# Another order of the first transfers, weights laid out by the host, and a new order of steps in a fused mixture-of-experts and attention kernel

### What does this kernel compute?

```python
# 1. gated MLPs: a shared one, and per sequence the 2 of 8 chosen by the router
rw = softmax(cond_8);  w, sel = top_k(rw, 2);  w = w / w.sum()
mlp(x, g, u, d) = (gelu_tanh(x @ g) * (x @ u)) @ d          # 128 -> 512 -> 128
c = mlp(x, shared) + sum_k w[b, k] * mlp(x, skill[sel[b, k]])
# 2. encoder with softmax-kernel (linear) attention, 16 heads of 64
q, k, v = c @ Wq, c @ Wk, c @ Wv
kf = exp(k @ proj.T * dn - diag(k) - max over all of k @ proj.T * dn) + eps   # qf: row maximum
attn = (qf @ (kf.T @ v)) / (qf @ sum(kf))
o1 = layernorm(c + attn @ Wo);  e = layernorm(o1 + elu(o1 @ W1 + b1) @ W2 + b2)
x = x + e
# 3. a 128x128 map per sequence
t = x @ sum_g(cond_8[b, g] * weight[g] * mask).T + bias
# 4. experts: 2 of 8 for each of the first 512 tokens by given indices, 128 -> 512 -> 128, exact gelu
x = x + sum_k expert_weight * (gelu(t @ w1[e]) @ w2[e]) + bias
```

### What does the change do?

The router logits move from the second place of SyncE's queue to the first of ScalarE's; behind them come the first 128 of 512 columns of the shared gate and up weights (64 KB each, before: 256 columns). The other 384 columns go to SyncE's queue behind the first half of x, and the second raw block waits for them. The host lays out the weights that were read in four, eight or sixteen rows of 512 B per partition so that each partition reads one contiguous piece. All four step lists are new; the steps are the same. Among the moves: the warming of the exponential's table goes from ahead of the first `k_exp` to among the last expert steps, the routing goes ahead of the split of x on VectorE, and GpSimd's last weight split goes behind all `k_proj` steps.

```diff
 "tensor"
-        c_in 0-3, c_out 0, c_in 4, c_out 1-2, c_in 5-6, c_out 3-4, c_in 7, c_out 5, c_in 8, fold_vo 0-1, c_out 6,
+        c_in 0-2, c_out 0, c_in 3, c_out 1, c_in 4, c_out 2, c_in 5, c_out 3, c_in 6, fold_vo 0, c_out 4, c_in 7-8,
...
-        c_out 19, y_tok 0, c_in 23, c_out 20-21, fold_m 2-3, c_out 22-23, k_proj 0-7, k_max 0, y_tok 1, k_max 1,
+        c_out 16-17, c_in 20-21, c_out 18-19, c_in 22-23, c_out 20, y_tok 0, c_out 21-23, k_proj 0-3, fold_m 2-3,
+        k_proj 4-7, k_max 0, y_tok 1, k_max 1, q_proj 0-3, ks 0, g 0, kvo 0, q_tr 0, q_proj 4, q_tr 1, attn 0, q_tr 2,
...
 "scalar"
-        router 0, c_in 0, w_split 0-1, c_in 1, h_split 0, d_split 0, h_split 1, c_in 2, h_split 2, d_split 1, c_in 3-4,
+        router 0, c_in 0, w_split 0, d_split 0, w_split 1, h_split 0, c_in 1, h_split 1, c_in 2, h_split 2, d_split 1,
...
-        k_proj 1-2, w_split 12, k_proj 3, w_split 13, k_proj 4-7, exp_table 0, k_exp 0, q_proj 0, k_exp 1-2, q_proj 1,
+        c_in 22-23, h_split 22-23, w_split 13, k_proj 0, y 1, k_proj 1-3, fold_m 2-3, k_proj 4-7, k_exp 0-1, q_proj 0,
...
+        w1 7, elu 6-7, w_split 21, f_in 22-23, exp_table 0, f_in 24-31""",
 "vector"
-        x_split 0, router 0, route 0, c_in 0, w_split 0, c_in 1, h_split 0-1, c_in 2, x_split 1, h_split 2, c_in 3-4,
+        router 0, route 0, x_split 0, w_split 0, c_in 0, h_split 0, c_in 1, h_split 1, c_in 2, x_split 1, h_split 2,
...
 "gpsimd"
-        w_split 10, d_split 4, w_split 11, k_proj 0-1, y 1, w_split 12, k_proj 2-3, w_split 13, k_proj 4-7, k_sum 0,
+        w_split 11-12, y 0-1, k_proj 0-7, w_split 13, k_sum 0, q_proj 0-2, q_exp 0, q_proj 3, q_exp 1-3, k_sum 1,
...
 SyncE's queue
-                sp.dma_start(dst.rearrange("p (c d) -> p c d", c=C), src).then_inc(arrived, 16)
+                sp.dma_start(dst, src).then_inc(arrived, 16)
...
             sp.dma_start(xT[:, 0:S], t["xT"][:, 0:S]).then_inc(d_x[0], 16)
-            sp.dma_start(lg[:, :, :], t["cond_8"].rearrange("(o b) e -> o b e", o=1).broadcast_to([P, B, E])).then_inc(d_lg, 16)
-            load_second(0, rows(t["shared_down"]))
+            sp.dma_start(stage[0][:, P:FF], t["gate_rest"]).then_inc(d_st[0], 16)
+            sp.dma_start(stage[1][:, P:FF], t["up_rest"]).then_inc(d_st[1], 16)
+            load_second(0, t["shared_down"])
...
-            sp.dma_start(wkT, t["wkT"].rearrange("(a p) d -> p a d", p=P)).then_inc(d_fold, 16)
+            for w, name in ((wvT, "wvT"), (wo, "wo"), (wqT, "wqT"), (wkT, "wkT")):
+                sp.dma_start(w.rearrange("p a d -> p (a d)"), t[name]).then_inc(d_fold, 16)
...
 ScalarE's queue
-            act.dma_start(stage[0][:, 0:RAW * P], t["shared_gate"][:, 0:RAW * P]).then_inc(d_g0, 16)
-            act.dma_start(stage[1][:, 0:RAW * P], t["shared_up"][:, 0:RAW * P]).then_inc(d_u0, 16)
-            act.dma_start(stage[0][:, RAW * P:FF], t["shared_gate"][:, RAW * P:FF]).then_inc(d_st[0], 16)
-            act.dma_start(stage[1][:, RAW * P:FF], t["shared_up"][:, RAW * P:FF]).then_inc(d_st[1], 16)
+            act.dma_start(lg[:, :, :], t["cond_8"].rearrange("(o b) e -> o b e", o=1).broadcast_to([P, B, E])).then_inc(d_lg, 16)
+            act.dma_start(stage[0][:, 0:P], t["gate_first"]).then_inc(d_g0, 16)
+            act.dma_start(stage[1][:, 0:P], t["up_first"]).then_inc(d_u0, 16)
...
 TensorE, c_in
-                        pe.wait_ge(d_g0, 16)
+                        pe.wait_ge(*((d_st[0], 16) if i else (d_g0, 16)))
...
-                        pe.wait_ge(d_u0, 16)
+                        pe.wait_ge(*((d_st[1], 16) if i else (d_u0, 16)))
...
 the host
+    def flat(w, p):
+        w = w.reshape(w.shape[:-2] + (w.shape[-2] // p, p, w.shape[-1]))
+        w = np.swapaxes(w, -3, -2)
+        return np.ascontiguousarray(w).reshape(w.shape[:-2] + (w.shape[-2] * w.shape[-1],))
```

More of the change, by code:

```diff
@@ L77 @@
     "tensor": """
-        c_in 0-3, c_out 0, c_in 4, c_out 1-2, c_in 5-6, c_out 3-4, c_in 7, c_out 5, c_in 8, fold_vo 0-1, c_out 6,
-        c_in 9, fold_vo 2, c_out 7, c_in 10-11, fold_vo 3, c_out 8-9, c_in 12-13, c_out 10-11, c_in 14, c_out 12,
-        fold_m 0, c_in 15-16, c_out 13-14, c_in 17-18, c_out 15-16, fold_m 1, c_in 19-20, c_out 17-18, c_in 21-22,
-        c_out 19, y_tok 0, c_in 23, c_out 20-21, fold_m 2-3, c_out 22-23, k_proj 0-7, k_max 0, y_tok 1, k_max 1,
-        q_proj 0-3, ks 0, g 0, kvo 0, q_tr 0, q_proj 4, q_tr 1, attn 0, q_tr 2, attn 1, q_tr 3, attn 2, ks 1, attn 3,
@@ L83 @@
[L83 to L87, removed]
@@ L88 @@
-        f_out 25, f_in 29, f_out 26, f_in 30-31, f_out 27, ln_norm 3, f_out 28-31""",
-    "scalar": """
-        router 0, c_in 0, w_split 0-1, c_in 1, h_split 0, d_split 0, h_split 1, c_in 2, h_split 2, d_split 1, c_in 3-4,
[L91 to L95, removed]
-        k_proj 1-2, w_split 12, k_proj 3, w_split 13, k_proj 4-7, exp_table 0, k_exp 0, q_proj 0, k_exp 1-2, q_proj 1,
[L97 to L101, removed]
@@ L102 @@
-    "vector": """
-        x_split 0, router 0, route 0, c_in 0, w_split 0, c_in 1, h_split 0-1, c_in 2, x_split 1, h_split 2, c_in 3-4,
[L104 to L113, removed]
@@ new lines @@
+        c_in 0-2, c_out 0, c_in 3, c_out 1, c_in 4, c_out 2, c_in 5, c_out 3, c_in 6, fold_vo 0, c_out 4, c_in 7-8,
+        c_out 5, c_in 9, c_out 6-7, c_in 10-11, fold_vo 1, c_out 8-9, c_in 12-13, c_out 10, fold_vo 2, c_out 11,
+        c_in 14-15, c_out 12-13, fold_m 0, c_in 16, c_out 14, c_in 17, fold_vo 3, c_in 18, c_out 15, c_in 19, fold_m 1,
+        c_out 16-17, c_in 20-21, c_out 18-19, c_in 22-23, c_out 20, y_tok 0, c_out 21-23, k_proj 0-3, fold_m 2-3,
+        k_proj 4-7, k_max 0, y_tok 1, k_max 1, q_proj 0-3, ks 0, g 0, kvo 0, q_tr 0, q_proj 4, q_tr 1, attn 0, q_tr 2,
@@ new lines @@
+        attn 1, q_tr 3, attn 2, ks 1, attn 3, g 1, ln_norm 0, w1 0-3, q_tr 4, q_proj 5, w2 0-3, q_proj 6, ln_norm 1,
+        q_proj 7, c2 0, f_in 0-1, kvo 1, f_in 2-3, f_out 0, f_in 4, f_out 1, f_in 5, f_out 2-3, f_in 6-7, f_out 4-5,
+        q_tr 5, f_in 8-9, f_out 6-9, f_in 10, q_tr 6, f_in 11, attn 4-5, q_tr 7, attn 6-7, f_in 12-13, f_out 10-11,
+        f_in 14, f_out 12-13, f_in 15, f_out 14, f_in 16, ln_norm 2, f_out 15, f_in 17-18, f_out 16, f_in 19, w1 4,
+        f_in 20, f_out 17, f_in 21, w1 5-7, f_in 22, f_out 18-21, f_in 23, w2 4-7, f_out 22, f_in 24-25, f_out 23,
@@ new lines @@
+        f_in 26, f_out 24, f_in 27, f_out 25, f_in 28-29, ln_norm 3, f_out 26, f_in 30-31, f_out 27-31""",
+    "scalar": """
+        router 0, c_in 0, w_split 0, d_split 0, w_split 1, h_split 0, c_in 1, h_split 1, c_in 2, h_split 2, d_split 1,
+        c_in 3, h_split 3, c_in 4, h_split 4, w_split 2-3, c_in 5-6, h_split 5-6, c_in 7, h_split 7, c_in 8, w_split 4,
+        c_in 9, h_split 8, fold_vo 0, h_split 9, d_split 2, c_in 10, w_split 5, c_in 11, h_split 10-11, w_split 6,
+        c_in 12-13, h_split 12, w_split 7, h_split 13, c_in 14, fold_vo 1, c_in 15, fold_vo 2, h_split 14, w_split 8-9,
+        h_split 15, w_split 10, c_in 16, h_split 16, c_in 17, w_split 11, d_split 3, h_split 17, c_in 18, fold_vo 3,
+        c_in 19, fold_m 0, h_split 18, y 0, fold_m 1, h_split 19, w_split 12, c_in 20-21, d_split 4, h_split 20-21,
+        c_in 22-23, h_split 22-23, w_split 13, k_proj 0, y 1, k_proj 1-3, fold_m 2-3, k_proj 4-7, k_exp 0-1, q_proj 0,
+        k_exp 2, q_proj 1, k_exp 3, q_proj 2-3, q_exp 0, k_exp 4, q_exp 1, k_exp 5, g 0, k_exp 6, q_exp 2-3, kvo 0,
+        q_tr 0, q_proj 4, q_tr 1-2, k_exp 7, q_tr 3, q_exp 4, g 1, w1 0-1, elu 0, w1 2-3, elu 1-3, q_proj 5, q_exp 5,
+        w_split 14-16, q_proj 6-7, q_exp 6, f_in 0, q_tr 4, w_split 17, f_in 1-2, kvo 1, f_in 3-7, w_split 18-20,
+        q_tr 5, f_in 8-9, q_exp 7, f_in 10, q_tr 6, f_in 11, q_tr 7, f_in 12-19, w1 4, f_in 20-21, w1 5-6, elu 4-5,
+        w1 7, elu 6-7, w_split 21, f_in 22-23, exp_table 0, f_in 24-31""",
@@ new lines @@
+    "vector": """
+        router 0, route 0, x_split 0, w_split 0, c_in 0, h_split 0, c_in 1, h_split 1, c_in 2, x_split 1, h_split 2,
+        c_in 3, h_split 3, c_in 4, h_split 4, c_in 5-6, h_split 5-6, c_in 7, h_split 7, c_in 8-9, h_split 8-9,
+        c_in 10-11, h_split 10, moe_coef 0, h_split 11, c_in 12, c2_acc 0, c_in 13, c2_acc 1, h_split 12-13, c_in 14,
+        h_split 14, c_in 15, h_split 15, c_in 16, h_split 16, c_in 17, h_split 17, c_in 18, fold_m 0, c_in 19,
+        h_split 18-19, fold_m 1, c_in 20-21, h_split 20-21, c2_acc 2, c_in 22-23, h_split 22-23, c2_acc 3, y_tok 0,
+        x_bias 0, k_proj 0-3, fold_m 2-3, k_proj 4-7, k_max 0-2, y_tok 1, c2_acc 4, q_proj 0, c2_acc 5, q_proj 1-2,
+        c2_acc 6, ks 0, c2_acc 7, q_proj 3, q_den 0-3, attn_sum 0, q_proj 4, attn_sum 1-2, ks 1, attn_sum 3, ln_stat 0,
+        ln_norm 0, q_den 4, ln_out 0, w1 0-3, elu 0-3, q_proj 5, enc_sum 0, ln_stat 1, ln_norm 1, w_split 14, ln_out 1,
+        q_proj 6, c2 0, w_split 15, f_base 0, w_split 16-17, q_den 5-6, q_proj 7, f_sum 0, q_den 7, attn_sum 4,
```

(45 more changed lines are left out.)

### Where does the old version spend its time?

How to read it: one execution, slowest core, us unless ns; L and a number is a source line. 1 busy time by engine, 2 the same in 40 slices (tenths; PEclk the granted TensorE clock), 3 DMA queues, 4 the chain that set the end, 5 groups by cost and what they waited for, 6 DMA issues and landing times.

```text
span 234.4 us, 3319 instructions
## 1 busy us (share of the span) xinstructions
PE 219.7 (94%) x1053; PEld 161.5 (69%) x1053; DVE 166.8 (71%) x338; ACT 147.2 (63%) x239; POOL 104.3 (45%) x79
## 2 busy tenths in 40 slices
PE   7799999999999997799899989967999999999995
PEld 5378778888888885664679635954678856576763
DVE  1786455588789995779699866879959374264565
ACT  2966477678546547988873128568794345986540
POOL 2334039165306996599999750318750042000010
PEclk9999999999999999999999999999999999999999
DMA  4399993410000000000530019100010101010002
GB/s 136 111 242 225 314 303 115 157 46 4 0 0 0 3 0 0 1 3 3 221 137 3 34 17 337 52 0 0 0 46 4 45 0 45 3 45 0 0 3 89
DMA packets 16961, 16.07 MB, mean 69 GB/s; under 512 B 1304, under 2 KB 13592, under 8 KB 16816
## 3 DMA queue, kind: packets, MB, share of 16 engines
q1 hardware_dynamic: 16368, 15.34, 22.3%
q10 hardware_dynamic: 576, 0.52, 0.7%
HBM read 15.32 MB, written 0.54 MB: 68 GB/s over the span
## 4 chain that ended last, share of the span: by engine, by line
PE 72%; POOL 9%; DMA 6%; DVE 4%; SPq 3%; issue 3%; ACT 1%; ACTq 0%; POOLq 0%
PE bank L752 14%; PE bank L754 13%; PE bank L753 13%; PE bank L955 10%; DMA kf<-in_wkT 4%; PE bank L898 4%; POOL prod L610 3%; PE bank L919 3%; PE bank L911 3%; POOL kfs L596 3%; PE bank L863 3%; PE bank L758 3%; POOL qf L602 2%; DMA lg<-in_cond 2%; PE bank L804 2%
## 5 line engine op out<-in xcount | busy, mean ns | idle before, releaser
L752 PE MATMUL bank<-xy,wring 128*128 128x512 f32 x76 | 35.5, 467 | 3.0 <-DVE xy L1163 1.7
L632 ACT ACTIVATE hs<-bank 128x512 f32<-128x512 f32 x32 | 18.8, 599 | 18.5 <-PE bank L754 16.8
L754 PE MATMUL bank<-xy,wring 128*128 128x512 f32 x76 | 29.9, 394 | 0.0
L753 PE MATMUL bank<-xy,wring 128*128 128x512 f32 x76 | 29.7, 391 | 0.0
L572 POOL TENSOR_TENSOR wring<-fbuf,wring 128x512 fp32r<-128x512 f32 x13 | 16.9, 1299 | 28.0 <-ACT wring L632 28.0
L632 ACT ACTIVATE sq<-bank 128x512 f32<-128x512 f32 x32 | 19.2, 601 | 15.5 <-PE bank L754 15.2
L632 ACT ACTIVATE qf<-bank 128x512 f32<-128x512 f32 x40 | 23.9, 598 | 7.9 <-PE bank L754 6.8
L752 PE MATMUL bank<-wring,xy 128*128 128x512 f32 x64 | 25.8, 404 | 1.8 <-ACT sq L632 1.6
L955 PE MATMUL bank<-hs,dring 128*128 128x512 f32 x56 | 27.1, 592 | 0.0
L754 PE MATMUL bank<-wring,xy 128*128 128x512 f32 x64 | 25.0, 391 | 0.0
L753 PE MATMUL bank<-wring,xy 128*128 128x512 f32 x64 | 25.0, 390 | 0.0
(11 more groups left out here) (145 smaller groups left out, 484.2 us busy)
## 6 DMA issues: line engine op xcount, KB each, us to landing
dring<-in_moe_w SPq DMA_DIRECT2D x8, 256.0 KB, 3.0
kf<-ce_scratch SPq DMA_DIRECT2D x1, 2048.0 KB, 7.0
kf<-in_moe_w SPq DMA_DIRECT2D x8, 256.0 KB, 5.7
fbuf<-in_skill_gate SPq DMA_DIRECT2D x4, 256.0 KB, 7.0
fbuf<-in_skill_up SPq DMA_DIRECT2D x4, 256.0 KB, 6.9
dring<-in_skill_down SPq DMA_DIRECT2D x4, 256.0 KB, 7.2
xT<-in_xT SPq DMA_DIRECT2D x2, 256.0 KB, 4.8
kf<-in_wvT SPq DMA_DIRECT2D x1, 512.0 KB, 5.5
```

The source lines that it names most:

```text
L632: return nc.scalar.activation(out, in_, f, **k)
L752: mm(out, lhs(1), rhs(0), start=start, stop=False)
L753: mm(out, lhs(0), rhs(1), start=False, stop=False)
L754: return mm(out, lhs(0), rhs(0), start=False, stop=stop)
```

### How fast was the old version?

| | before |
|---|---|
| median of 3 runs | 236.15 us (235.75 to 238.94) |
| profiled execution | 236.28 us, span 234.4 us |
| TensorE (PE) busy | 219.7 us, 94% |
| VectorE (DVE) busy | 166.8 us, 71% |
| ScalarE (ACT) busy | 147.2 us, 63% |
| GpSimd (POOL) busy | 104.3 us, 45% |
| DMA | 16961 packets, 16.07 MB, 13592 of the packets under 2 KB |
| chain that ended last | PE 72%, POOL 9%, DMA 6%, DVE 4% |

### Did it help?

New time over old: 1.0209, so slower.

The changed kernel took 241.93 us (median of 10 runs, 241.03 to 243.13) against 237.11 us of the kernel before beside it: a ratio of 1.0209, with a 95% interval of 1.0170 to 1.0247. It is slower, clear of the noise, where a gain of 1.6% was forecast; whether by more than 2% is open. The profiled execution took 239.81 us, the shortest of twelve, with a span of 238.0 us against 234.4 us: its trace shows 3.6 of the 4.8 us.

A forecast was written before the change was run, and what follows sets the result against it. TensorE was taken to bound the kernel, busy 219.7 of 234.4 us. 236.15 - 1.9 (opening) - 0.2 (middle transfers) - 1.7 (new step order) = 232.3 us, between 228.5 and 236.0.

The forecast's parts named there:

- the new order: New step lists, working on TensorE's idle time from 69 us on: 1.7 us counted as won.
- the start of the sum: The 236.15 us from which the prediction subtracted its gains.
- the middle transfers: Transfers made shorter by the host's layout; the wait they ended at 25.11 us was 0.20 us; perhaps 0.2 us gained.
- the other idle time: TensorE idle 2.8 us from 69 to 112 us, 5.7 from 112 to 163, 2.8 behind 228; 1.7 us won.
- the certain part: Opening: logits land near 3.2 us, routing ends 2.5 us earlier, third up product near 9.5 us; 1.9 us gained.
- The way to slower that was named: Late GpSimd split holding query projections 1.3 us, table loads 2.6 us, half the opening's gain lost: 239.1 us, chance 0.06.

The follow-up runs named there:

- the two timings of the change: The changed kernel timed twice without edit, against the kernel before: first 241.93 us (ratio 1.0209), again 241.17 us without one execution of 245.71 us (1.0121).

### Why was the prediction wrong?

**The main cause.** The new step lists, not the transfers, made the kernel slower, by two steps in them. With the fold of the first attention weights and the warming of the exponential's table put back to their old places, and the rest of the change kept, the kernel took 237.98 us against 237.18 us of the kernel before (ratio 1.0028, 1.0001 to 1.0056), where the change as a whole had 241.93 against 237.11 (1.0209). The fold alone put back gave 239.76 us (1.0100), the table alone 238.99 us (1.0069). With all four old lists on the new transfers it took 237.97 us (1.0019), with the new lists on the old transfers 246.27 us (1.0349). So the step of the prediction that failed is the new order: counted as 1.7 us won, it cost 4.0 us on the new transfers (241.93 against 237.97). Another 1.0 us of the miss lies in the start of the sum, 236.15 us, where ten runs of the kernel before gave 237.11.

**That the host's layout shortens the middle transfers and gives perhaps 0.2 us.** The first half held and the second missed. The key weights landed 2.7 us earlier, at 22.45 instead of 25.11 us: 1.3 us by a shorter transfer (8.85 instead of 10.14 us) and 1.4 us because it was issued earlier (13.56 instead of 14.93 us). But the new TensorE list puts the fold that needs them behind seven gated inputs and four outputs instead of nine and six, and reaches it at 20.5 us. TensorE waited 1.99 us where it had waited 0.20. The diff showed this move, the timeline of before priced what was taken out from ahead of it (two inputs and two outputs, 18 matmuls of 0.23 us, 4.1 us), and the prediction compared the landing with the old place of the fold alone. This is the first of the two places where the order lost. The wait costs 1.4 to 2.2 us, by the run with the fold alone put back against the two timings of the change (241.17 and 241.93 us).

**That the new order wins 1.7 us of the other idle time.** No row gave this share of the idle time. The lists lost there instead, and this is the second place. The warming of the table had used ScalarE's idle time while VectorE formed the key maximum; without it the load of 1.28 us started at 93.71 us, behind the maximum, and the first exponential at 95.00 us, 1.4 us behind the maximum, where it had followed within 0.1 us before. The query projections wait for ScalarE at that point: 1.01 us at 97.72 us, behind 0.71 us for GpSimd's split, where before the change they had waited once, for 1.21 us. From the key maximum to the first expert product the trace loses 0.9 us. With the warming alone put back the kernel was 2.2 to 2.9 us faster than with the whole change, so by the runs this is the larger of the two losses; a trace accounts for 0.8 us of it. The Trainium skill, "ScalarE: Activation LUTs", section What ACT_TABLE_LOAD costs, gives 1283 ns for the load, as measured here, and 2.66 us for a whole switch with its drain; here 1.29 us lie between the load's start and the exponential, and the measurement decides.

**That the opening is the certain part, with 1.9 us gained.** In the trace of the changed kernel the third up product came 0.36 us earlier; with the old lists on the new transfers it came 1.54 us later. The logits were expected at 3.2 us and came at 5.11: first in their queue, they still took 4.35 us, against 4.66 behind x. x was taken to land at 4.1 us as before, but the rest of the first weights, 384 KB, now stood right behind it in its queue, and in a trace of the old lists on the new transfers it was there at 5.07 us. The 64 KB gate piece, half the size, landed 1.5 us later than the 128 KB one (5.83 against 4.31 us). The term was priced as if transfers in flight together did not slow each other. With the old lists the new transfers gave nothing: 237.97 us, a ratio of 1.0019 (0.9985 to 1.0053). With the new lists, which need the key weights early, they were worth 4.3 us (246.27 us on the old transfers, 241.93 on the new).

**The way to slower that was named.** It foresaw harm from the table's move and from GpSimd's late weight split, and gave 239.1 us with a chance of 0.06. It put the table's cost among the expert steps, where the traces show 0.33 us of it, and not behind the key maximum, where the step had been taken away. GpSimd's split did hold a query product for 0.71 us, but the next one waited 1.01 us for ScalarE in any case. The fold, the larger wait in the trace, it did not name.

**What stays open.** The trace of the changed kernel accounts for 3.6 us; the medians of the two timings lie 3.4 and 4.8 us above the kernel before. A lower granted clock in some executions may be part of the rest: the executions of the first timing show 0.977 to 1.000 in the mean, the trace of before 0.999. It is not all of it: one at 1.000 took 241.07 us, 1.3 us more than the traced one at 1.000, and the two at 0.977 and 0.978 took 242.02 and 241.84 us, less than three at 0.986 (242.98 to 243.13 us). No run separated it. GpSimd's late weight split was not moved back alone; with the fold and the table put back and this split still late, 0.8 us are left over the kernel before.

### What carries over to other kernels?

A step that was placed to start just as its data lands must be checked against the landing time, not against the landing time of the order it replaces: earlier data does not help when the step moves up by more. When a step that does no work for the result (a table warmed, a buffer touched) is moved, look at what waits where it stood; its price shows at the old place. And transfers put ahead on a second queue, or right behind the first piece, can slow what was there: x, first in its queue both times, came 0.95 us later here. The piece that is waited for should be priced with everything that is in flight beside it.

### What did the runs show of the hardware?

A wait of TensorE can cost more than itself. With the new lists on the old transfers it waited 3.74 us at the fold, and from 26 to 31 us it had a granted clock of 0.50, where the changed kernel's trace, after a wait of 1.99 us at the same step, kept 1.00. The same steps from there to the key maximum took 73.0 us against 69.9: 3.1 us besides the wait. It can happen behind short idle times too: with the table's warming put back TensorE had 0.50 from 95 to 97 us, behind a wait of 1.47 us for the key maximum, where the changed kernel's trace, behind the same wait, kept 1.00.

The opening shows the same. Between the warming matmuls, which end at 3.9 us, and the first product TensorE idles 0.4 us before the change and about 2 us after it. In the trace of the changed kernel the pairs of raw products behind it then start 0.85 us apart (7.66 and 8.51 us), at a granted clock of 1.00; with the fold alone put back 1.71 us apart (8.53 and 10.24 us), at 0.50 from 8 to 10 us. With the old lists on the new transfers the first pair took 2.08 us, against 1.12 in the changed kernel's trace; the clock recorded there is 1.00, so that this one ran at half the clock is read off its length alone. The Trainium skill, "TensorE: Matmul & The Clock Gate", Part 1, gives 1.2 GHz for an idle TensorE and 2.4 GHz for a busy one; the steps of 1.71 and 0.85 us agree with that factor of two.

A smaller transfer, first or second in a queue of its own, landed later than a larger one had: 64 KB took 4.6 us from issue to landing, the 8 KB of logits ahead of it 4.35 us, while the other queue had transfers of 192 to 256 KB under way. Before the change a piece of 128 KB, first in its queue, had taken 3.5 us.
